# Low pieces by head, output weights held stationary, and the gate of token tiles 0 to 2 apart from tile 3

## What was changed

GpSimd's low pieces of group 0 are made head by head: two heads of wo between two key chunks, the other two and the attention outputs after the last chunk. In groups 0 to 6 wo is the stationary operand (128 of its columns at a time) and the attention outputs of all 448 tokens the moving one, so the banks hold the sum transposed; group 0 fills banks 0 and 1 first and waits for the score banks only before banks 2 and 3. After group 6 ScalarE copies the four banks to SBUF, and in the last group, which keeps the old form, four full-precision products with the identity per tile turn the copy back and add it. The gate runs in two parts, tiles 0 to 2 and tile 3.

```diff
+        def wo_low_head(h):
+            low = nc.gpsimd.tensor_tensor(shared.wo_s[1][:, 0, h], shared.wo_raw[0][:, h], f32(shared.wo_s[0][:, 0, h]), ALU.subtract)
+            low.then_inc(shared.wo_lo if h == REP - 1 else pieces, 1)
+
+        def attn_low_head(h):
+            low = nc.gpsimd.tensor_tensor(shared.attn_s[1][:, 0, h], shared.attn_raw[0][:, :, h],
+                                          f32(shared.attn_s[0][:, 0, h]), ALU.subtract)
+            low.then_inc(shared.attn_lo if h == REP - 1 else pieces, 1)
+
         def batch(b, last):
             for g in range(1, HKV + 1 - last):
                 for c in range(NC):
                     if last and g == HKV - 1 and c == 1:
-                        wo_low(nc, pool, nc.gpsimd, shared, 0, 0)
+                        pool.wait_ge(shared.wo_hi, 1)
+                        for h in range(REP // 2):
+                            wo_low_head(h)
                     k_low(k_item(b, g, c), (g * NC + c) % 2, c)

         with pool.Fori(0, B - 1) as b:
             batch(b, False)
         batch(B - 1, True)

-        attn_low(nc, pool, nc.gpsimd, shared, 0, 0)
+        for h in range(REP // 2, REP):
+            wo_low_head(h)
+        pool.wait_ge(shared.attn_hi, 1)
+        for h in range(REP):
+            attn_low_head(h)
...
-                        pe.wait_ge(sv_free, sv_item(b, g, SCORES - 1) + (RING + 1))
-                    project_group(nc, pe, shared, n[0], n[0], n[0] == 0)
+                        project_first(nc, pe, shared, sv_free, sv_item(b, g, SCORES - 1) + (RING + 1))
+                    else:
+                        project_group(nc, pe, shared, n[0], n[0])
...
+def project_turned(nc, shared, c, h, u, first, last):
     for n, (a, m) in enumerate(PASSES):
-        mm = nc.tensor.matmul(shared.low_banks[0:ROWS, t, :],
+        mm = nc.tensor.matmul(shared.low_banks[:, c, 0:TOK], shared.wo_s[a][:, u, h, c * P:(c + 1) * P],
+                              shared.attn_s[m][:, u, h].rearrange("p b s -> p (b s)"), start=(first and n == 0),
+                              stop=(last and n == len(PASSES) - 1), skip_group_check=True)
+    return mm
+
+
+def project(nc, shared, banks, t, h, u, first, last):
+    for n, (a, m) in enumerate(PASSES):
+        mm = nc.tensor.matmul(banks[0:ROWS, t, :],
                               shared.attn_s[a][:, u, h].rearrange("p b s -> p (b s)")[:, t * ROWS:(t + 1) * ROWS],
                               shared.wo_s[m][:, u, h, :], start=(first and n == 0),
                               stop=(last and n == len(PASSES) - 1), skip_group_check=True)
     return mm


-def project_group(nc, pe, shared, g, u, first=False):
+def project_first(nc, pe, shared, sv_free, scores_read):
+    pe.wait_ge(shared.attn_lo, 1)
+    pe.wait_ge(shared.wo_lo, 1)
+    for half in (range(RING), range(RING, DC)):
+        if half[0] == RING:
+            pe.wait_ge(sv_free, scores_read)
+        for h in range(REP):
+            for c in half:
+                mm = project_turned(nc, shared, c, h, 0, h == 0, False)
+    mm.then_inc(shared.group_done, 1)
+
+
+def project_group(nc, pe, shared, g, u):
     pe.wait_ge(shared.attn_lo, g + 1)
     pe.wait_ge(shared.wo_lo, g + 1)
     for h in range(REP):
-        for t in range(NTT):
-            mm = project(nc, shared, t, h, u, first and h == 0, False)
+        for c in range(DC):
+            mm = project_turned(nc, shared, c, h, u, False, False)
     mm.then_inc(shared.group_done, 1)
...
+        for c in range(DC):
+            act.wait_ge(turned_done, c + 1)
+            nc.scalar.activation(turned[:, c, :], acc[:, c, 0:TOK], ACT.Copy).then_inc(turned_copied, 1)
...
+        for p, (t0, t1) in enumerate(PARTS):
+            act.wait_ge(gate_steps, p * GATE_STEPS + 4)
+            nc.scalar.activation(exps[:, t0:t1, :], shifted[:, t0:t1, :], ACT.Exp).then_inc(exp_ready, 1)
...
-        project_group(nc, pe, shared, HKV - 2, 0)
+        pe.wait_ge(shared.attn_lo, HKV - 1)
+        pe.wait_ge(shared.wo_lo, HKV - 1)
+        for c in range(DC):
+            for h in range(REP):
+                mm = project_turned(nc, shared, c, h, 0, False, h == REP - 1)
+            mm.then_inc(turned_done, 1)

         pe.wait_ge(shared.attn_lo, HKV)
         pe.wait_ge(shared.wo_lo, HKV)
+        pe.wait_ge(small_copied, 2)
         for t in range(NTT):
             for h in range(REP):
-                mm = project(nc, shared, t, h, 1, False, h == REP - 1)
+                project(nc, shared, yT_banks, t, h, 1, h == 0, False)
+            for c in range(DC):
+                if t == 0:
+                    pe.wait_ge(turned_copied, c + 1)
+                mm = nc.tensor.matmul(yT_banks[0:ROWS, t, c * P:(c + 1) * P], turned[:, c, t * ROWS:(t + 1) * ROWS],
+                                      ident[:, :], start=False, stop=(c == DC - 1), skip_group_check=True)
             mm.then_inc(acc_done, 1)
...
+        transpose_y(0)
+        transpose_y(1)
+        mid_and_logits(0)
+        transpose_y(2)
+        mid_and_logits(1)
+        mid_and_logits(2)
+        transpose_y(3)
+        mid_and_logits(3)
+        mid_transposes(0)
         pe.wait_ge(midT_ready, 1)
-        for t in range(NTT):
-            nc.tensor.matmul(acc[0:ROWS, t, :], midT[:, t * ROWS:(t + 1) * ROWS], bT[:, :], start=True, stop=True).then_inc(delta_ready, 1)
+        delta(0)
+        mid_transposes(1)
+        delta(1)
+        delta(2)
+        pe.wait_ge(midT_ready, 2)
+        delta(3)
...
-            nc.vector.scalar_tensor_tensor(out=y[:, t], in0=acc[0:ROWS, t, :], scalar=tanh_g[:, 0:1], in1=x_tok[:, t],
+            nc.vector.scalar_tensor_tensor(out=y[:, t], in0=yT_banks[0:ROWS, t, :], scalar=tanh_g[:, 0:1], in1=x_tok[:, t],
...
+        def gate_head(p):
+            t0, t1 = PARTS[p]
+            tt, done = slice(t0, t1), p * GATE_STEPS
+            dve.wait_ge(z_banked, t1)
+            nc.vector.tensor_copy(z[:, tt, :], z_bank(p)).then_inc(z_ready, 1)
+            dve.wait_ge(z_ready, p + 1)
...
+        def gate_rest(p):
+            t0, t1 = PARTS[p]
+            tt, done = slice(t0, t1), p * GATE_STEPS
+            nc.vector.tensor_tensor(ties[:, tt], ties[:, tt], earlier[:, tt], ALU.mult).then_inc(gate_steps, 1)
...
+                                    gates[:, tt, :, None].broadcast_to([ROWS, t1 - t0, EXPERTS, RANK]),
+                                    ALU.mult).then_inc(mid_ready, 1)
+
+        def mid_turned(p):
+            cols = slice(PARTS[p][0] * ROWS, PARTS[p][1] * ROWS)
+            dve.wait_ge(midT_banked, p + 1)
+            nc.vector.tensor_copy(midT[:, cols], yT_banks[0:ER, 0, cols]).then_inc(midT_ready, 1)
...
+        gate_head(0)
+        gate_rest(0)
+        gate_head(1)
+        mid_turned(0)
+        gate_rest(1)
+        mid_turned(1)
```

More of the change, by code:

```diff
@@ L42 @@
 LORA_SCALE = 16.0 / float(np.sqrt(16.0))
+PARTS = ((0, 3), (3, 4))
+GATE_STEPS = 11
 EPS = 1e-5
@@ L558, in attention_part @@
     q_hi, q_lo = sem("q_hi_ready"), sem("q_lo_ready")
-    blank = sem("blank_ready")
+    blank, pieces = sem("blank_ready"), sem("low_pieces")
     ctx_v = context_views(ctx_in)
@@ L1040, in split_low @@
     attn_low(nc, dve, nc.vector, shared, n, u)
-def project(nc, shared, t, h, u, first, last):
+def project_turned(nc, shared, c, h, u, first, last):
     for n, (a, m) in enumerate(PASSES):
-        mm = nc.tensor.matmul(shared.low_banks[0:ROWS, t, :],
+        mm = nc.tensor.matmul(shared.low_banks[:, c, 0:TOK], shared.wo_s[a][:, u, h, c * P:(c + 1) * P],
[5 more added lines that the diff above has]
+        mm = nc.tensor.matmul(banks[0:ROWS, t, :],
                               shared.attn_s[a][:, u, h].rearrange("p b s -> p (b s)")[:, t * ROWS:(t + 1) * ROWS],
@@ L1097, in output_part @@
     midT = sb("midT", [ER, TOK])
+    turned = sb("turned", [P, DC, TOK])
     acc = shared.low_banks
@@ L1101, in output_part @@
     sp_passed = sem("o_sp_passed")
+    turned_done, turned_copied = sem("turned_done"), sem("turned_copied")
     x_loaded, small_loaded, group_done = sem("o_x_loaded"), sem("small_loaded"), shared.group_done
@@ L1115, in output_part, with z_bank @@
     SMALL = 16 * (4 + DC)
+    def z_bank(p):
+        t0, t1 = PARTS[p]
+        return acc[0:ROWS, t0, 0:(t1 - t0) * (ER + EXPERTS)].rearrange("p (t n) -> p t n", t=t1 - t0)
     block = ctx.enter_context(nc.Block())
@@ L1176, in _ @@
         y_transposed(3)
-        act.wait_ge(gate_steps, 4)
-        nc.scalar.activation(exps[:, :, :], shifted[:, :, :], ACT.Exp).then_inc(exp_ready, 1)
+        for p, (t0, t1) in enumerate(PARTS):
+            act.wait_ge(gate_steps, p * GATE_STEPS + 4)
+            nc.scalar.activation(exps[:, t0:t1, :], shifted[:, t0:t1, :], ACT.Exp).then_inc(exp_ready, 1)
     @block.tensor
@@ L1194, in _ @@
         mm.then_inc(small_banked, 1)
-        project_group(nc, pe, shared, HKV - 2, 0)
+        pe.wait_ge(shared.attn_lo, HKV - 1)
[4 more added lines that the diff above has]
+            mm.then_inc(turned_done, 1)
```

(60 more changed lines are left out.)

## What the kernel has to compute

```python
x = x + tanh(g_xattn[0]) * (softmax(rope(norm(x) @ wq) @ rope(ctx @ wk).T / sqrt(128) + mask) @ (ctx @ wv)) @ wo
n = norm(x)
gates = softmax over the top 2 of 4 of (n @ Wr.T)
delta = sum over experts of gates * ((n @ A.T) @ B.T) * 4
x = x + tanh(g_ffn[0]) * delta
```

## Baseline

| quantity | value |
| --- | --- |
| time, median of 3 (lowest to highest) | 2018.76 us (2017.32 to 2021.54) |
| the profiled execution, its time and its span | 2019.31 us, 2017.6 us |
| TensorE matmul busy | 1983.7 us (98%) |
| VectorE, ScalarE, GpSimd busy | 1238.8, 1032.6, 310.6 us |
| granted TensorE clock, mean | 0.995 |

### One profiled run, no edit

How to read it: one execution, slowest core, us unless ns; L and a number is a source line. 1 busy time by engine, 2 the same in 40 slices (tenths; PEclk the granted TensorE clock), 3 DMA queues, 4 the chain that set the end, 5 groups by cost and what they waited for, 6 DMA issues and landing times. The chain is left out here.

```text
span 2017.6 us, 32928 instructions
## 1 busy us (share of the span) xinstructions
PE 1983.7 (98%) x12372; PEld 1770.3 (88%) x12372; DVE 1238.8 (61%) x2639; ACT 1032.6 (51%) x1750; POOL 310.6 (15%) x221
## 2 busy tenths in 40 slices
PE   7999999999999999999999999999999999999898
PEld 7888889888899988998899998999889998999775
DVE  6756566565666566666666666566666566556634
ACT  6555545555545455555544555455644455545531
POOL 5511111101111111111111111111111111111200
PEclk9999999999999999999999999999999999999998
DMA  7711112211211112221111112221111102121360
GB/s 231 256 40 35 33 20 44 35 25 25 41 12 34 35 17 44 35 35 20 38 21 24 33 20 41 35 35 20 39 25 34 25 14 41 35 33 15 82 227 19
DMA packets 74903, 94.39 MB, mean 47 GB/s; under 512 B 22692, under 2 KB 49444, under 8 KB 74760
## 3 DMA queue, kind: packets, MB, share of 16 engines
q1 hardware_dynamic: 73608, 85.10, 20.3%
q10 hardware_dynamic: 1152, 7.34, 0.9%
HBM read 76.64 MB, written 15.77 MB: 46 GB/s over the span
## 5 line engine op out<-in xcount | busy, mean ns | idle before, releaser
L655 POOL TENSOR_TENSOR k_lo<-k_work,k_hi 128x500 fp32r<-128x500 f32 x192 | 244.4, 1286 | 1546.9 <-ACT k_hi L688 1546.9
L788 PE MATMUL low_banks<-wv_hi,cT_hi 128*125 128x256 f32 x1536 | 444.0, 289 | 0.0
L788 PE MATMUL low_banks<-wv_hi,cT_lo 128*125 128x256 f32 x1536 | 431.8, 281 | 0.0
L788 PE MATMUL low_banks<-wv_lo,cT_hi 128*125 128x256 f32 x1536 | 431.6, 281 | 0.0
L990 DVE TENSOR_TENSOR pT<-t_banks,pT 125x448 fp32r<-125x448 f32 x384 | 236.3, 622 | 244.8 <-ACT pT L752 244.8
L965 DVE CUSTOM_DVE_ANT_0 prob<-low_banks,mask_t 112x500 f32<-112x500 f32 x384 | 259.2, 678 | 175.6 <-PE low_banks L812 174.1
L752 ACT ACTIVATE pT<-t_banks 125x448 fp32r<-125x448 f32 x384 | 205.0, 543 | 310.3 <-PE t_banks L824 309.3
L727 ACT ACTIVATE prob<-prob,neg_max 112x1500 f32<-112x1500 f32 x128 | 198.6, 1551 | 287.1 <-DVE neg_max L970 286.3
L772 PE MATMUL low_banks<-cT_hi,wk_hi 128*128 128x500 f32 x768 | 312.0, 406 | 0.0
L772 PE MATMUL low_banks<-cT_hi,wk_lo 128*128 128x500 f32 x768 | 298.6, 389 | 0.0
L772 PE MATMUL low_banks<-cT_lo,wk_hi 128*128 128x500 f32 x768 | 298.3, 388 | 0.0
(11 more groups left out here) (127 smaller groups left out, 2906.8 us busy)
## 6 DMA issues: line engine op xcount, KB each, us to landing
stage<-in_ctx_dram SPq DMA_DIRECT2D x72, 250.0 KB
attn_by_head<-attn SPq DMA_DIRECT2D x65, 112.0 KB, 1.7
wq_raw<-in_L_xattn_wq_dram SPq DMA_DIRECT2D x7, 1024.0 KB, 6.1
q_raw<-q_by_head SPq DMA_DIRECT2D x64, 112.0 KB, 4.9
inv_b<-inv_by_head SPq DMA_DIRECT2D x64, 112.0 KB, 5.1
head_rows<-in_ctx_dram SPq DMA_DIRECT2D x24, 250.0 KB
mask_t<-in_mask_BxSxS_ff_dram SPq DMA_DIRECT2D x16, 328.1 KB
stage<-in_L_xattn_wo_dram SPq DMA_DIRECT2D x4, 1024.0 KB, 6.5
```

Source lines behind the costliest of these rows:

```text
L655: nc.gpsimd.tensor_tensor(k[1][:, c * SC:(c + 1) * SC], k_rot[:, s], f32(k[0][:, c * SC:(c + 1) * SC]), ALU.subtract).then_inc(k_lo, 1)
L788: mm = nc.tensor.matmul(sv_banks[0:ST, m % 2, t * PAIR:(t + 1) * PAIR], cT[a][:, d, tile * ST:(tile + 1) * ST], w[1][mv][:, d, g * DH:g * ...
```

## Measured

About level: a run takes 0.34% less time than it did.

| quantity | before | after |
| --- | --- | --- |
| time, median of 7 runs each (lowest to highest) | 2020.5 us (2017.32 to 2021.97) | 2013.22 us (2011.0 to 2014.81) |
| ratio after to before, 95% interval | | 0.9966 (0.9955 to 0.9977) |
| the profiled execution, its time and its span | 2019.31 us, 2017.6 us | 2014.81 us, 2013.1 us |
| TensorE matmul busy | 1983.7 us | 1981.3 us |

The change makes the kernel faster by 0.34%, about 7 us. The two profiled executions differ in the stages ahead of the change too: the same instruction of the last step came at 1884.00 us with the change and at 1882.28 us without it. So times are counted from a mark, the start of ScalarE's high piece of group 0's wo. From there to the end of the span it is 135.32 us before and 129.10 us after, 6.22 us less.

The account below looks back on a forecast made before the run. TensorE, through the output projection's chain of waits, was taken to set the end: 2018.8 - 2 (low pieces) - 9 (narrower matmuls) + 4 (turning back) - 1 (gate), about 2010.8 us, between 2006 and 2015.5; faster 0.86.

Parts of the forecast that it names:

- Seven groups at 448 instead of 512 columns: Output projection, seven groups: fewer streamed columns per matmul save about 1.28 us a group, together 9 us.
- The products that turn the sum back: Last group: 16 full-precision identity products, 32 instructions of 128 columns at 0.125 us, cost 4 us on the path.
- The four copies on ScalarE: After the turned projection: the copies hide under the last group.
- The feared way to no gain: Projection: loading 128 stationary columns not hidden, pace stays 0.231 us, 9 us vanish, about 2019.8 us; same 0.10.
- The low pieces and the earlier start: Before the projection: scores about 3 us sooner, GpSimd's total work unchanged, gap may lower the clock; 2 us gained.
- The two-part gate: Gate: tiles 0 to 2 start after tile 3's normalisation; 1 us gained, 3.5 us if products ran at full clock.

## Looking back

### Why the prediction was right, but for the terms of the low pieces and of the gate

The prediction was 2010.8 us, between 2006 and 2015.5, faster; the measured time is 2013.22 us, a ratio of 0.9966 to the kernel before. The forecast gain was 8.0 us, the measured one 7.3 us; the other 1.7 us of the distance is the kernel before, which took 2020.5 us in these runs and not 2018.8 us. The main cause of the gain is the projection with wo as the stationary operand: with the old form put back and all else as changed, the kernel took 2017.73 us, a ratio of 0.9995 (0.9986 to 1.0004), so that the rest of the change is not told apart from zero (the interval leaves room for a gain of 2.8 us). By the stages of the two profiles the narrower matmuls gained about 8.9 us (forecast 9), turning the sum back lost 3.5 us (forecast 4), the low pieces with the earlier start gained 0.5 us (forecast 2) and the gate 0.3 us (forecast 1).

- Seven groups at 448 instead of 512 columns, forecast 9 us: right. The matmuls went from 0.231 to 0.206 us, groups 2 to 6 lost 6.18 us and group 1's stretch 1.41 us. The first projected group (the 48 matmuls with wo in the last step) would have lost another 1.3 us (9.82 against 11.13 us, both at the full clock), but did not, for the reason below.
- The products that turn the sum back, forecast 4 us on the path: right in kind, 0.87 us a tile and 3.51 us in all. The four copies on ScalarE are not on the chain, as forecast.
- The feared way to no gain, that loading 128 stationary columns would not hide under 448 moving ones, did not come: the pace of 0.206 us shows it.
- The low pieces and the earlier start, forecast 2 us gained: this term was mis-sized. It was seen rightly that a sum of two SBUF tiles on VectorE would get through early (it went from 4.17 to 0.90 us), that TensorE's wait for it would shrink (3.94 to 0.66 us), and that GpSimd's low pieces would then hold the first projected group. But GpSimd's total work did not stay, as the prediction had it: in pieces it ended 14.42 us behind the mark (the start of ScalarE's high piece of group 0's wo) instead of 13.45 us, and the group started 2.13 us earlier where 2.7 us were forecast. And the lower clock took more than the 0.7 us that the forecast left for it. Behind 3.27 us without work the group ran its first ten or so matmuls at about 0.37 us, the granted clock of the group was 0.85, and it took 11.43 us; with TensorE kept at work in that gap it took 9.82 us at 1.00. That leaves about 0.5 us (2.13 - 1.6), and that much is not the pieces' own: with GpSimd's two subtractions whole again the group ended 0.76 us earlier in the profile, and the kernel took 2011.73 us, a ratio of 0.9963. In that form the long wait and the lower clock behind it fall on the scores, where TensorE also waits for VectorE to read the banks; they took 6.28 us at a granted clock of 0.74, against 5.52 us at 1.00 with the pieces, so the lower clock cost about 0.8 us there and 1.6 us in the group, which is one dense row of matmuls.
- The two-part gate, forecast 1 us: mis-sized too. It is 0.31 us by the profile, and with one gate put back the kernel took 2013.03 us (ratio 0.9968), the same. The first part comes behind tile 3's normalisation as forecast, but that is not what holds it: VectorE stood another 1.21 us for TensorE's products. Then it waits for ScalarE's load of the exponential's table, 1.28 us on the chain; before, that load was over before its input came, and ScalarE stood 0.95 us for the input. Three of the four last products still follow the second part, and all run at the lower clock in both kernels (7.44 us for 8 instructions, 7.18 us before; the granted clock was 0.50 in both stretches). Whether TensorE kept at work there would bring the products to the full clock was not tried.

The Trainium skill (SBUF — State Buffer, section "SBUF: two separate sides") says that a GpSimd instruction that reads SBUF and a VectorE one with two SBUF inputs lock each other out, the first holding the port for its whole length. The traces agree: behind one subtraction of 4.56 us a sum that took 0.68 us elsewhere in the same trace took 4.17 us, and between two pieces 0.90 us. The Trainium skill (TensorE: Matmul & The Clock Gate, section "HAM oscillation — how this bites in real kernels") tells of bursts of matmuls that each start at the lower clock because the engine stood idle between them. The traces agree for this one gap: the group took 11.43 us behind it and 9.82 us with the gap filled.

### What to carry to other kernels

When a wait is taken away from TensorE, look where the next one falls: if the work that it waits for does not shrink in sum, the idle time only moves, and here it cost more in front of a dense row of matmuls (1.6 us) than in front of a stretch that another engine paces (0.8 us). In a dense stretch the columns that stream are what is paid for, so count matmuls times moving columns for both ways round. Here both forms need 48 matmuls a group, because a tile of tokens holds 112 stationary columns and a tile of wo 128, and the form with wo standing still streams 448 columns in each instead of 512. That was worth 0.025 us on each of the 288 matmuls of groups 1 to 6, and it paid for 3.5 us of turning the result back.

### What the runs showed of the hardware

A wait of 3.27 us ahead of the same 48 matmuls cost 1.6 us in one execution (11.43 us at a granted clock of 0.85) and 2.7 us in another (12.50 us at 0.76), against 9.82 us at 1.00, so the price of one idle gap is not a fixed one. A GpSimd subtraction of 4.04 us took 4.57 us when it was cut in four. A full-precision product with 128 moving columns cost 0.109 us an instruction at the full clock (0.87 us for 8), hardly more than the 0.103 us of one with 68 columns (1.65 us for 16); 0.125 us had been allowed for it.
